# Layer 1 of a four-layer gated cross-attention stack: its two norms moved into the attention loop, its feed-forward part joined into one stage, its quantisation done in two operations with 32-bit integers between them

## What was changed

The norm of the attention output, the gated addition to x, the norm of x, its transposition and its largest values by block go into the loop of `attention_l1`, one block per step, on DVE, POOL and PE; the loop gets two more steps at its end. Quantising the layer's weights moves to another place in the DVE's step. `quantise` becomes two operations: the first multiplies, takes the minimum and writes 32-bit integers, so that the conversion rounds, and the second reads these. `l1_hidden` and `l1_output` become one stage, `l1_ffn`, without the barrier between them; the largest value over the partitions comes from a transpose, a reduction and a matmul with a row of ones in place of POOL's reduction over partitions; the bias of W_out becomes a matmul of its own into each output tile. The loads of `load_att3` are issued inside `l2_inputs`, and the bias column of layer 2 is read from `cols` in place of a load of its own. The core of the diff:

```diff
+                @block.sync
+                def _(sp):
+                    for dst, n in ((l3q, "l3_wq"), (l3k, "l3_wk"), (l3v, "l3_wv")):
+                        sp.dma_start(dst, a[n]).then_inc(s_w["att3"], 16)
+                    sp.dma_start(l3o, a["l3_wo"].rearrange("(t p) d -> p t d", p=P)).then_inc(s_w["att3"], 16)
+                    for i, n in enumerate(("l3_w1", "l3_w2")):
+                        sp.dma_start(arena_a[:, i], a[n].rearrange("e h i -> h e i")).then_inc(s_w["a3"], 16)
+                    sp.dma_start(arena_a[:, 2].rearrange("p e (a d) -> p e a d", a=2),
+                                 a["l3_w3"].rearrange("e (a p) d -> p e a d", p=P)).then_inc(s_w["a3"], 16)
...
-                    pe.wait_ge(s_w["misc"], 16 * 4)
-                    pe.matmul(ps[3][:, 0:P], xT[:, 0:P], w_sq["l2o"], start=True, stop=True).then_inc(s_bias, 1)
...
-                for i in range(-1, NB + 4):
+                for i in range(-1, NB + 6):
...
+                            if b >= 6:
+                                pe.wait_ge(s_xc, b - 5)
...
+                    def turn_normed(b):
+                        pe.wait_ge(s_xn, b + 1)
+                        pe.wait_ge(s_c[Q], min(b + 7, NB))
+                        pe.wait_ge(s_res, min(b + 3, NB))
+                        if b:
+                            pe.wait_ge(s_xc, b)
+                        pe.transpose(ps[y_bank][:, P:2 * P], x_rows[:, b, :], ident).then_inc(s_xt, 1)
...
+                        if has(i - 5):
+                            turn_normed(i - 5)
...
+                        if i >= NB + 2:
+                            busy(pe, 1, 0)
...
+                    def statistics(b):
+                        v.wait_ge(s_res, b + 1)
+                        v.bn_stats(block_stats[:, b % 2, :], v_tok[:, b, :]).then_inc(s_bs, 1)
+                    def moments_of(b):
+                        v.wait_ge(s_bs, b + 1)
+                        v.bn_aggr(moments[:, b, :], block_stats[:, b % 2, :]).then_inc(s_mv, 1)
+                    def add_output(b):
+                        v.wait_ge(s_mv, b + 1)
+                        v.wait_ge(s_row, 2)
+                        v.scalar_tensor_tensor(out=v_tok[:, b, :], in0=v_tok[:, b, :], scalar=moments[:, b, 0:1],
+                                               in1=b_row["lno_g"], op0=ALU.subtract, op1=ALU.mult).then_inc(s_cent, 1)
+                        v.wait_ge(s_cent, b + 1)
+                        v.wait_ge(s_xb, b + 1)
+                        v.wait_ge(s_rs, b + 1)
+                        v.scalar_tensor_tensor(out=x[:, b, :], in0=v_tok[:, b, :], scalar=rstd[:, b, 0:1],
+                                               in1=x[:, b, :], op0=ALU.mult, op1=ALU.add).then_inc(s_xa, 1)
+                    def x_statistics(b):
+                        v.wait_ge(s_xa, b + 1)
+                        v.bn_stats(block_stats[:, 2 + b % 2, :], x[:, b, :]).then_inc(s_xs, 1)
+                        v.wait_ge(s_xs, b + 1)
+                        v.bn_aggr(ctx_moments[:, b, :], block_stats[:, 2 + b % 2, :]).then_inc(s_xm, 1)
+                    def copy_normed(b):
+                        v.wait_ge(s_xt, b + 1)
+                        v.tensor_copy(qT[:, blk(b)], ps[y_bank][:, P:2 * P]).then_inc(s_xc, 1)
+                    def largest_of(b):
+                        v.wait_ge(s_xn, b + 1)
+                        v.tensor_reduce(largest[:, b:b + 1], x_rows[:, b, :], AX_X, ALU.max,
+                                        apply_absolute_value=True).then_inc(s_top, 1)
...
                         if has(i - 3):
                             store(i - 3)
+                        if has(i - 6):
+                            copy_normed(i - 6)
                         if has(i - 1):
                             reciprocals(i - 1, 1)
                             copy(i - 1, VC, v_b[(i - 1) % 2][:, 0:512])
@@ -2074,6 +2145,14 @@
                         if has(i - 2):
                             copy_turned(i - 2, 2)
                             copy_output(i - 2, 0)
+                        if has(i - 3):
+                            statistics(i - 3)
+                        if has(i - 5):
+                            largest_of(i - 5)
+                        if has(i - 3):
+                            moments_of(i - 3)
+                        if 3 <= i < 13:
+                            quantise_weights(v, weights, i - 3)
                         if has(i):
                             copy(i, VL, v_b[i % 2][:, 512:1024])
                         if has(i - 1):
@@ -2082,16 +2161,18 @@
                             copy_output(i - 2, 1)
                         if has(i + 1):
                             copy(i + 1, K1, k_b[(i + 1) % 2][:, 512:1024])
+                        if has(i - 4):
+                            add_output(i - 4)
                         if has(i):
                             maxima(i, 0)
                         if has(i - 1):
                             reciprocals(i - 1, 2)
                         if has(i):
                             maxima(i, 1)
+                        if has(i - 4):
+                            x_statistics(i - 4)
                         if has(i + 1):
                             copy(i + 1, K0, k_b[(i + 1) % 2][:, 0:512])
-                        if 3 <= i < 13:
-                            quantise_weights(v, weights, i - 3)
...
-                    for b in range(NB):
-                        for r in (1, 0, 3, 2):
-                            normalise(b, r)
-        def l1_after():
...
-                    norm.vector(v, ch, v_tok[:], v_tok[:], 1e-5)
-                    v.wait_ge(s_row, 3)
-                    ch.link(v.tensor_tensor(v_tok[:], v_tok[:], over(b_row["lno_g"], NB), ALU.mult))
-                    ch.link(v.tensor_tensor(x[:], x[:], v_tok[:], ALU.add))
-                    norm.vector(v, ch, x[:], xn[:], 1e-5)
-                    v.tensor_reduce(tiny[:, 0:1], flat(xn), AX_X, ALU.max, apply_absolute_value=True)\
-                        .then_inc(s_max, 1)
-                    v.wait_ge(s_max, 2)
-                    scales(v, ch, 1, 1, 32767.0)
-                    for c in range(NC):
-                        w = part(xn, c).rearrange("p t d -> p (t d)")
-                        quantise(v, ch, w, w, tiny[:, 2:3], tiny[:, 1:2], -32768.0, 32767.0, s_xn)
...
+                    def add_bias(b):
+                        gp.tensor_tensor(x[:, b, :], x[:, b, :], b_row["lno_b"], ALU.add).then_inc(s_xb, 1)
+                    def output_rstd(b):
+                        gp.wait_ge(s_mv, b + 1)
+                        gp.tensor_scalar(rstd[:, b, 0:1], moments[:, b, 1:2], EPS, None, ALU.add).then_inc(s_rr, 1)
+                        gp.wait_ge(s_rr, b + 1)
+                        gp.tensor_tensor(rstd[:, b, 0:1], rstd[:, b, 0:1], stat[:, 5, 0:1], ALU.pow).then_inc(s_rs, 1)
+                    def norm_rows(b):
+                        gp.wait_ge(s_xm, b + 1)
+                        gp.tensor_scalar(rstd[:, b, 1:2], ctx_moments[:, b, 1:2], EPS, None, ALU.add).then_inc(s_xr, 1)
+                        gp.wait_ge(s_xr, b + 1)
+                        gp.tensor_tensor(rstd[:, b, 1:2], rstd[:, b, 1:2], stat[:, 5, 0:1], ALU.pow).then_inc(s_xq, 1)
+                        gp.wait_ge(s_xq, b + 1)
+                        gp.tensor_scalar(x_rows[:, b, :], x[:, b, :], ctx_moments[:, b, 0:1], rstd[:, b, 1:2],
+                                         ALU.subtract, ALU.mult).then_inc(s_xn, 1)
...
+                    for b in range(NB + 3):
+                        if b < NB:
+                            normalise(b, 1)
+                            normalise(b, 0)
+                            add_bias(b)
+                            normalise(b, 3)
+                        if 0 <= b - 2 < NB:
+                            output_rstd(b - 2)
+                        if b < NB:
+                            normalise(b, 2)
+                        if b >= 3:
+                            norm_rows(b - 3)
...
         def quantise(v, ch, dst, src, scale, inverse, low, high, ready=None):
-            ch.link(v.tensor_scalar(dst, src, scale, ROUND, ALU.mult, ALU.add))
-            ch.link(v.tensor_scalar(dst, dst, ROUND, high, ALU.subtract, ALU.min))
-            last = v.tensor_scalar(dst, dst, low, inverse, ALU.max, ALU.mult)
+            whole = dst.bitcast(I32)
+            ch.link(v.tensor_scalar(whole, src, scale, high, ALU.mult, ALU.min))
+            last = v.tensor_scalar(dst, whole, low, inverse, ALU.max, ALU.mult)
...
+                    def spread(i):
+                        pe.wait_ge(s_top, i + 1)
+                        pe.transpose(ps[one_bank][0:1, 0:P], tiny[:, 0:1], ident).then_inc(s_row, 1)
+                        pe.wait_ge(s_one, i + 1)
+                        pe.matmul(ps[one_bank][:, P:P + 1], ones[0:1, :], tiny[0:1, 3:4], start=True, stop=True)\
+                            .then_inc(s_all, 1)
+                    for g in range(4):
```

(183 more changed lines are left out.)

## The program it belongs to

```python
def layernorm(t):                       # layer 1: g = 1, b = 0
    return (t - mean(t)) * rsqrt(var(t) + 1e-5)

def quantize_a16(t):                    # one scale for the whole tensor
    amax = clip(max(abs(t)), 1e-8)
    scale = 32767 / amax
    return clip(round(t * scale), -32768, 32767) / scale

def layer_1(x, ctx):
    y = attention(layernorm(x), ctx) @ Wo           # 8 heads of 64
    x = x + g_xattn[1] * (layernorm(y) * ln_o_g + ln_o_b)
    h = quantize_a16(layernorm(x)) @ q8(W_in) + b_in     # 128 -> 512
    h = quantize_a16(gelu(h))
    return x + g_ffn[1] * (h @ q8(W_out) + b_out)        # 512 -> 128
```

## Baseline

| | before |
|---|---|
| median of 3 runs | 1336.02 us |
| the profiled execution | 1334.47 us, span 1332.7 us |
| TensorE (PE) busy | 1136.7 us, 85% |
| VectorE (DVE) busy | 779.5 us, 58% |
| GpSimd (POOL) busy | 578.5 us, 43% |
| ScalarE (ACT) busy | 567.7 us, 43% |
| granted TensorE clock, mean | 0.927 |

### One profiled run, no edit

The page is one execution under the profiler, slowest core; times in us unless marked ns, Lnnn a source line. Parts: engine busy times, 40 slices in busy tenths (PEclk is TensorE's granted clock), DMA queues, the critical chain, the costliest instruction groups (busy, mean ns, idle before and its releaser), DMA issues. The chain is left out here.

```text
span 1332.7 us, 24808 instructions
## 1 busy us (share of the span) xinstructions
PE 1136.7 (85%) x8776; PEld 751.1 (56%) x8776; DVE 779.5 (58%) x1757; ACT 567.7 (43%) x1673; POOL 578.5 (43%) x644
## 2 busy tenths in 40 slices
PE   5899888699999958687998799978978999988790
PEld 3566545477777723563665355435556777755350
DVE  3685634556666585595784555346855666644632
ACT  3454343144555314034552256004664677671260
POOL 3476353523333431032563244554755665550334
PEclk9999799599999978899998899989998999997895
DMA  9100132100000000210001222110000000000122
GB/s 323 62 2 14 32 67 49 30 1 2 1 2 1 1 0 2 92 43 1 2 2 33 77 68 62 54 26 1 2 2 1 2 1 2 2 2 1 51 68 71
DMA packets 36439, 41.90 MB, mean 31 GB/s; under 512 B 3448, under 2 KB 30464, under 8 KB 35504
## 3 DMA queue, kind: packets, MB, share of 16 engines
q1 hardware_dynamic: 31312, 28.84, 7.0%
q0 software_dynamic: 4864, 9.97, 3.4%
q10 hardware_dynamic: 144, 1.50, 0.3%
HBM read 30.34 MB, written 9.96 MB: 30 GB/s over the span
## 5 line engine op out<-in xcount | busy, mean ns | idle before, releaser
L315 PE MATMUL bank<-small 128*128 128x512 f32 x378 | 186.8, 649 | 9.8 <-PEq L1280 6.6
L1558 POOL DMA_INDIRECT oT_s<-token_rows,token_of x88 | 86.6, 984 | 157.2 <-POOLq L1280 89.2
L882 ACT ACTIVATE work<-bank 128x1024 f32<-128x1024 f32 x96 | 98.3, 1024 | 117.8 <-PE bank L704 117.8
L797 DVE TENSOR_REDUCE kv<-bank 128x8 f32<-128x1024 f32 x96 | 117.0, 1224 | 53.8 <-PE bank L695 53.8
L315 PEld LDWEIGHTS bank<-small 128*128 128x128 f32 x378 | 77.4, 211 | 103.2 <-issue 103.0
L2146 POOL TENSOR_TENSOR work<-work,tiny 128x512 f32<-128x512 f32 x64 | 66.1, 1041 | 127.9 <-DVE tiny L2048 127.8
L695 PE MATMUL bank<-kv,qT 32*128 32x512 f32 x384 | 105.5, 655 | 9.9 <-POOL kv L645 9.9
L2552 ACT ACTIVATE work<-bank,tiny 128x128 f32<-128x128 f32 x256 | 92.0, 429 | 13.9 <-DVE tiny L2490 13.9
L653 POOL TENSOR_TENSOR kv<-kv,small 128x512 f32<-128x512 f32 x48 | 50.1, 1044 | 90.4 <-DVE kv L805 90.4
L2618 POOL TENSOR_TENSOR kv<-arena_b 128x640 f32<-128x640 f32 x32 | 48.8, 1545 | 77.9 <-DVE arena_b L2479 77.9
L704 PE MATMUL bank<-kv 32*128 32x256 f32 x512 | 72.6, 398 | 1.0 <-ACT work L882 1.0
(11 more groups left out here) (389 smaller groups left out, 2741.6 us busy)
## 6 DMA issues: line engine op xcount, KB each, us to landing
sorted_y<-kv SPq DMA_DIRECT2D x22, 256.0 KB, 2.3
arena_a<-in_l_w_dram SPq DMA_DIRECT2D x2, 1024.0 KB, 9.8
work<-in_l_rows_dram SPq DMA_DIRECT2D x1, 2048.0 KB, 9.4
small<-in_small_dram ACTq DMA_DIRECT2D x1, 1468.0 KB, 6.4
oT_s<-token_rows,token_of POOLq DMA_INDIRECT x88, 2.8
two_T<-in_ctxT_dram SPq DMA_DIRECT2D x1, 1024.0 KB, 11.2
arena_a<-in_l_gate_dram SPq DMA_DIRECT2D x1, 1024.0 KB, 9.0
arena_a<-in_l_up_dram SPq DMA_DIRECT2D x1, 1024.0 KB, 11.6
```

Of the source, the lines that this page charges most:

```text
L315: pe.matmul(ps[bank][:], ident, wsq[:, 0:4, :].rearrange("p n d -> p (n d)"), start=True, stop=True)
L797: v.tensor_reduce(at, banks[:, 2 * h:2 * h + 2, :].rearrange("p g (j k) -> p g j k", j=4), AX_X, ALU.max, negate=True).then_inc(s_mx, 1)
L882: s.activation(prob[b % 2][:, h * 1024:(h + 1) * 1024], banks[:, 4:6, :].rearrange("p g k -> p (g k)"), ACT.Exp, scale=scale)\
L1558: g.indirect_dma_start(tile_in[:, j % GROUP, :], None, token_rows[layer], bass.IndirectOffsetOnAxis(ap=token_of[:, j:j + 1], axis=0))\
```

## Forecast, written ahead of the run

TensorE was taken to bound the attention loop, VectorE and barriers in series the stretch behind it. 30 + 9 - 2 + 9 - 3.5, some 43 us, less 2 us for clock, gave 1295 us, between 1286 and 1307.

## On the chip

Change in run time: -2.3%.

The changed kernel took 1306.01 us (median of four runs, 1303.84 to 1310.34) against 1335.61 us for the kernel before on the same chip: a ratio of 0.977 with an interval of 0.9748 to 0.9793, 29.6 us faster. The profiled execution took 1303.84 us, its span 1302.0 us.

What follows compares the result with a forecast made beforehand.

Steps and rivals of the forecast that it cites:

- The stretch behind the loop: Layer 1, last store to quantised x: 42.2 us replaced by 7.4, 1.6, 1.9 and 1.0 us, 30 us less.
- the output stage: Layer 1's output loop, to the end of the last addition: from 21.8 to about 23.5 us, 2 us more.
- the norms' move: Norms go from behind the attention loop into VectorE's and GpSimd's free time inside it, where TensorE sets the pace.
- one more transpose per block: Attention loop: the only cost the loop pays, about 0.2 us per block, in all 3.5 us.
- The loads' issue off the path: Layer 1's last addition to layer 2's first: 12.4 us, mostly barriers and layer 3's load issue, fall to about 3.
- The early start of the hidden layer: Quantised x to hidden quantisation: 14 us matmuls begin at once, Gelu table loaded earlier; 26.0 to 17.3 us, 9 less.
- the price of the bias matmul: Output loop: 16 matmuls at 0.24 us and four more for the bias make TensorE need 4.8 us per chunk.
- Quantising in two operations: Output loop: quantising loses a third, but TensorE's 4.8 us per chunk sets the time, about 23.5 us.
- the 2 us taken off for matmuls at a lower clock: Allowance against the summed gain of some 43 us, for matmuls at a lower clock after the thin tail.

## Afterwards

### Why the prediction came near, and where it missed

The forecast was 1295 us, between 1286 and 1307, with a chance of 0.95 for faster; 1306.0 us is inside the range, close to its upper end. It expected 41 us less and 29.6 us came. The stretch behind the loop took 5.7 us more than forecast, the output stage 6.7 us and the loop 0.6 us; the other two lie within 0.4 us.

**The main cause of the gain is the norms' move out of a serial stretch into a loop that TensorE fills.** This step held: with the norms put back behind the loop and all else as changed, the kernel took 0.9896 of the time before in place of 0.977, some 17 us more, and the trace 18.6 us more. The loop had been bounded by TensorE (busy 40 of 40 us at full clock); VectorE rose from 26.1 to 30.7 us of 40 and GpSimd from 13.4 to 23.6 us, without becoming the limit. Taking the loads' issue off the path gave most of the rest (9.7 us by the trace); the earlier start of the hidden layer gave 8.4 us by the rows, and the longer output stage took the same 8.4 us back.

**The loop was to pay 3.5 us for one more transpose per block, and paid 4.2 us, in part for another reason.** A full step grew from 11.89 to 12.00 us (VectorE's first maxima at 415.01, 426.89 and 438.78 us before, at 427.47 and 439.47 us after), and one added transpose holds TensorE 0.11 us from its start to the next matmul's (451.64 to 451.75 us). At the last full step the loop was 1.8 us behind; the other 2.3 us came at its end, which the prediction had left out, so that the nearness of the total is partly luck. There GpSimd delays: its last four normalisations took 4.25 us back to back before, and 5.4 us with the bias and the power operations between them, while TensorE waited 0.99, 0.41 and 0.19 us for them.

**The loads' issue off the path: held.** 9 us were forecast for the gap between layer 1's last addition and layer 2's first; it fell from 12.4 to 2.6 us, and with the loads put back in a stage of their own it was 12.2 us again.

**The early start of the hidden layer: held.** 17.3 us were forecast from the first quantised x to the quantisation of the hidden layer, 17.6 us came, 26.0 us before. No run took this step back by itself, so its 8.4 us are read from the rows.

**The step that failed most is the price of the bias matmul.** The prediction said that "TensorE, with 16 matmuls at 0.24 us and four more for the bias, needs 4.8 us per chunk". The right engine was named as the limit, and the term was mis-sized: the chunk took 6.0 us, the output stage 30.2 us in place of 23.5 us. With the bias matmul made over 128 rows a tile took 1.12 us in place of 1.50 us; so the one row costs 0.38 us per tile, 6.1 us in all. With the bias added by GpSimd, which was idle, the kernel took 0.970 of the time before in place of 0.977, and the output chunk 3.6 us, 0.90 us per tile. A bias matmul therefore cost 1.50 - 0.90 = 0.60 us where 0.24 us had been counted, and without it 9.6 us are saved. Another 2.7 us of the output stage came from the unread matmuls ahead of it, which ended that long after the first chunk was quantised.

The Trainium skill, on the page TensorEngine Tiling (Array Packing), Key Properties, says that changing the tiling mode drains TensorE. The extra 0.38 us per tile, where one row and 128 rows alternate, would fit that; whether a one-row matmul runs in another mode no run here shows.

**The stretch behind the loop was sized too small, 11.9 us for 17.6 us.** The last blocks' norms took 9.2 us and not 7.4 us, because each of the last blocks passes VectorE, GpSimd and back in turn. The scales took 3.1 us and not 1.9 us. The stage change was read from the gap before, 1.6 us, and took 4.25 us: the unread matmuls of the loop's last steps ran 2.6 us longer than VectorE's work. With fewer of them here and ahead of the output stage the kernel took 0.9734 of the time before in place of 0.977, with overlapping intervals; in the trace the stage change took 1.64 us and the output stage 1.8 us less, while a wait for TensorE at a lower clock grew by 1.4 us. The same wait, at a clock as low, stands in the trace with the bias on GpSimd, which kept these matmuls; so that their going lowered the clock is not shown.

**Quantising in two operations gave almost nothing here.** The prediction counted a third off VectorE's quantisation but let TensorE set the output loop's pace, and so it was: with three operations put back, the trace was 0.8 us longer and the output stage the same 30.2 us. VectorE had been the limit of that loop before, when TensorE waited 1.05 and 0.60 us for the third and fourth chunk; the bias matmuls had made TensorE the limit, and a shorter quantisation only gave VectorE more idle time there. With the bias on GpSimd, VectorE's waits ahead of the two middle additions were down to 0.31 and 0.36 us, less than the 1.23 us of the operation left out, so that there the saving should count; that was not run.

Of the 2 us taken off for matmuls at a lower clock the hidden matmuls needed nothing: all of them took 13.97 us both times. The lower clock cost time elsewhere on the path: the ten unread matmuls ahead of the output took 6.25 us at a mean granted clock of 0.72, and 4.56 us at 1.00 in the run with the bias on GpSimd.

### What to carry to other kernels

A serial chain of norms behind a loop is worth its length if the loop's limit is an engine that the chain does not use: read the free time of the others in the loop and the slots between their waits, and count the drain of the last blocks in full, here 9.2 us. Before a helper engine's work is moved onto the engine that sets the pace, price it by a matmul of the same shape in the same company; here an idle engine did it without making the stage longer. Matmuls whose results nobody reads belong where they end before the data they bridge to arrive; take them away one group at a time, and compare the granted clock with more than one trace of the kernel that keeps them.

### What the runs showed of the hardware that was not expected

A float32 matmul of one row by 128 columns amid matmuls of 128 rows cost 0.38 us more per visit than the same matmul over all 128 rows, though it has 1/128 of the rows: 1.50 us against 1.12 us per tile of five matmuls.

VectorE's multiply and minimum from float32 to 32-bit integers took 1.29 us over 128x2048 numbers, and the operation back 1.28 us, the price of the float32 forms in the kernel before (1.29 and 1.28 us).

TensorE's granted clock rose at different moments in executions with the same instructions up to that point: from the loop's last store to the feed-forward stage the code of the changed kernel and of the one with the bias on GpSimd is the same, and the four transposes behind the stage change took 0.63 us in one and 1.09 us in the other. The mean granted clock of the 9 us around it was 0.86 and 0.54.

VectorE's subtraction and multiplication with two inputs in memory took 0.34 us alone and 1.03 us beside a GpSimd normalisation that ran from 449.04 to 450.08 us. The timeline rows of the changed kernel, one near the loop's end and one behind it:

```profile
449.20 1.03 DVE L2113 SCALAR_TENSOR_TENSOR v_tok<-v_tok,moments,small 128x128 f32<-128x128 f32 x1
...
470.42 0.34 DVE L2113 SCALAR_TENSOR_TENSOR v_tok<-v_tok,moments,small 128x128 f32<-128x128 f32 x1
```

The Trainium skill, on the page SBUF — State Buffer, Who interferes with whom, says that a VectorE instruction with two inputs in SBUF contends with a GpSimd instruction that reads SBUF; the trace agrees, 1.03 against 0.34 us. In the full steps of the loop this operation took 0.41 to 0.43 us in a slot that ended with 0.83 us of waiting for TensorE, so there it cost nothing.
